# A graph network of two layers on one core: 22 of 98 output blocks taken through the first norm during the message stage

**Profiler page.** How to read it: one execution, slowest core, us unless ns; L and a number is a source line. 1 busy time by engine, 2 the same in 40 slices (tenths; PEclk the granted TensorE clock), 3 DMA queues, 4 the chain that set the end, 5 groups by cost and what they waited for, 6 DMA issues and landing times. The chain is left out here.

```text
span 5392.4 us, 86631 instructions
## 1 busy us (share of the span) xinstructions
PE 4017.2 (74%) x26830; PEld 2983.3 (55%) x26830; DVE 3813.5 (71%) x6389; ACT 3023.6 (56%) x5247; POOL 2561.7 (48%) x1586
## 2 busy tenths in 40 slices
PE   8133327887999999999999999976776555555553
PEld 6122224444677777777777777755665454555553
DVE  4111108998677777777777777766665489999998
ACT  1000003443566666666666666644443389999999
POOL 7167770000566666666666666658877600000000
PEclk9666669999999999999999999988778767677776
DMA  9955559997455555555555555545566579999997
GB/s 397 426 131 86 85 75 368 410 410 303 172 210 210 210 208 208 208 208 208 208 209 209 209 208 208 207 172 114 116 127 153 114 307 395 396 394 395 396 394 270
DMA packets 342604, 1312.22 MB, mean 243 GB/s; under 512 B 46066, under 2 KB 98034, under 8 KB 267194
## 3 DMA queue, kind: packets, MB, share of 16 engines
q1 hardware_dynamic: 198358, 873.99, 42.6%
q0 software_dynamic: 98752, 230.92, 18.1%
q10 hardware_dynamic: 45428, 206.53, 9.4%
HBM read 821.77 MB, written 489.49 MB: 243 GB/s over the span
## 5 line engine op out<-in xcount | busy, mean ns | idle before, releaser
L792 DVE TENSOR_TENSOR tl<-tf,th 128x512 f16<-128x512 f32 (+1 forms) x784 | 1054.9, 1401 | 266.7 <-ACT th L745 266.7
L863 POOL TENSOR_TENSOR usum<-usum,ub 128x1024 f32<-128x1024 f32 x196 | 643.9, 3285 | 667.8 <-DVE ub L805 667.7
L705 PE MATMUL pc<-w2h,th 128*128 128x256 f16 x3136 | 855.4, 273 | 1.4 <-DVE ub L805 1.4
L707 PE MATMUL pc<-w2h,tl 128*128 128x256 f16 x3136 | 855.4, 273 | 0.0
L706 PE MATMUL pc<-w2l,th 128*128 128x256 f16 x3136 | 855.3, 273 | 0.0
L757 ACT ACTIVATE sq<-ub 128x1024 f32<-128x1024 f32 x196 | 207.2, 1057 | 779.0 <-DVE ub L805 779.0
L1265 PE MATMUL wr<-ident,wt 128*128 128x128 f32 x1568 | 317.6, 369 | 437.8 <-ACT wt L1289 437.8
L742 ACT ACTIVATE tf<-pt,bias,scale 128x512 f32<-128x512 f32 (+1 forms) x784 | 612.1, 781 | 9.5 <-PE pt L695 9.5
L745 ACT ACTIVATE th<-pt,bias,scale 128x512 f16<-128x512 f32 (+1 forms) x784 | 616.1, 786 | 0.0
L396 PE MATMUL comb<-rows_x,sel 128*128 128x256 f32 x980 | 269.9, 440 | 456.1 <-DMA rows_x<-in_x,gsrc 300.3
L866 POOL TENSOR_TENSOR qsum<-qsum,sq 128x1024 f32<-128x1024 f32 x196 | 548.9, 2800 | 0.0
(11 more groups left out here) (181 smaller groups left out, 9732.8 us busy)
## 6 DMA issues: line engine op xcount, KB each, us to landing
agg<-zrows SPq DMA_DIRECT2D x198, 1024.0 KB, 9.7
xb<-in_x SPq DMA_DIRECT2D x195, 512.0 KB, 9.5
ab<-agg SPq DMA_DIRECT2D x195, 512.0 KB, 8.8
xc<-in_x SPq DMA_DIRECT2D x195, 512.0 KB, 4.6
ac<-agg SPq DMA_DIRECT2D x195, 512.0 KB, 5.6
ubuf<-ub ACTq DMA_DIRECT2D x195, 512.0 KB, 4.7
un<-ubuf SPq DMA_DIRECT2D x97, 1024.0 KB, 9.1
xn<-in_x SPq DMA_DIRECT2D x97, 1024.0 KB, 7.3
```

The costliest lines, as they stand in the source:

```text
L705: nc.tensor.matmul(o, th[s][:, k, c], w2h[:, k, :], start=(k == 0), stop=False)
L707: last = nc.tensor.matmul(o, tl[s][:, k, c], w2h[:, k, :], start=False, stop=(k == KH - 1))
L792: nc.vector.tensor_tensor(tl[s][:, m, 0:n], tf[:, m, 0:n], th[s][:, m, 0:n], ALU.subtract).then_inc(tl_ready, 1)
L863: nc.gpsimd.tensor_tensor(usum[0:P], usum[0:P], ub[s][0:P], ALU.add).then_inc(usum_done, 1)
```

**Starting point.**

| | before |
|---|---|
| device time, median of 3 | 5392.49 us (5388.11 to 5393.85) |
| the profiled execution | 5394.05 us, its span 5392.4 us |
| busy over the span | PE 4017.2, DVE 3813.5, ACT 3023.6, POOL 2561.7 us |
| message stage | from about 3640 to about 4320 us of the span |
| last stage | from about 4330 to the end |
| mean granted clock of PE | 0.861 of full speed |

**Computes.**

```python
# layer 0
agg = segment_sum(x[src], dst, N)
z   = (1 + eps_gin) * x + agg
t   = relu(batchnorm(z @ W1 + b1, g1, bt1))                     # statistics over all rows
u   = t @ W2 + b2 + x
h   = relu(batchnorm(u, g2, bt2))                               # statistics over all 100,000 rows
x1  = layernorm(x + h)                                          # over the 256 features of a row
# layer 1
msg = edge_weight * (x1 @ W.T)[dst]
out = layernorm(x1 + segment_sum(msg, src, N))
```

**Modification.** Of the 98 blocks of the last stage the first 22 (`NX`) now pass batch norm, relu, the add of `x` and the first norm inside the message stage, a quarter of a block for each group of edges, on groups 0 to 87 and a few behind them. The finished block `x1` is stored into `agg`, the table of the first layer, which nobody reads any more ("the dead table"). In the last stage these 22 are spread evenly among the 76 others: such a block loads `x1` in place of `x`, no `ubuf`, and goes straight to the second half. The loops of both stages are unrolled. With this come some smaller changes: the gathers of `ubuf` have a ring of six tiles (`URING`) in place of four and read their indices from `gdst` directly (the copies `picked` are gone), the targets of the adds have columns of their own in place of a ring, the statistics of the second batch norm are finished at the head of the message stage in place of the end of the main pass, and 5 blocks in place of 6 are loaded ahead of the last stage.

```diff
+NX = 22
+URING = 6
...
+        order, early_next, full_next = [], 0, NX
+        for i in range(NE + 1):
+            if (i * NX + (NE + 1) // 2) % (NE + 1) >= NE + 1 - NX:
+                order.append((early_next, None))
+                early_next += 1
+            else:
+                order.append((full_next, full_next - NX))
+                full_next += 1
+        x1v = row_blocks(agg, sh, EG)
...
@@ message stage, SP
+                def load_early(e):
+                    after(sp, f_ut, (e - EBUF + 1) * 4)
+                    load_u(sp, e, e)
+                    if e >= EBUF:
+                        sp.wait_ge(x1_stored[e % EBUF], loaded(e - EBUF))
+                    load_x(sp, e, e, xve)
...
+                for g in range(NG):
+                    load(g)
+                    if g % 4 == 0 and g // 4 + 2 < NX:
+                        load_early(g // 4 + 2)
...
@@ message stage, POOL
-                    pool.wait_ge(m_picked, g + 1)
+                    after(pool, m_y, g - URING + 1)
...
-                def both(g, slot, use):
-                    gather(g + 2, *back(slot, use, -2))
-                    add(g - 4, slot, use - 1)
-
-                for g in range(6):
-                    gather(g, g % ERING, g // ERING)
-                over(pool, 4, NG - 2, ERING, both)
-                for g in range(NG - 6, NG):
-                    add(g, g % ERING, g // ERING)
+                for g in range(URING):
+                    gather(g)
+                for g in range(NG):
+                    add(g)
+                    if g + URING < NG:
+                        gather(g + URING)
...
@@ message stage, DVE
+                def early_y(h):
+                    e, q = h // 4, h % 4
+                    dve.wait_ge(f_wr, h + 1)
+                    if q == 0:
+                        dve.wait_ge(xn_loaded[e % EBUF], loaded(e))
+                    y = xn[e % EBUF][:, 2 * q:2 * q + 2, :].rearrange("p g d -> p (g d)")
+                    nc.vector.tensor_tensor(y, fwr[:, :], y, ALU.add).then_inc(f_y, 1)
+
+                def early_stats(h):
+                    e, q = h // 4, h % 4
+                    dve.wait_ge(f_y, h + 1)
+                    last = nc.vector.bn_stats(fest[:, e % 2, q, :],
+                                              xn[e % EBUF][:, 2 * q:2 * q + 2, :].rearrange("p g d -> p d g"))
...
+                for g in range(NG):
+                    group(g, scales(g - 1) if g else [])
+                    late = []
+                    if g >= 6 and (g - 6) % 4 == 0 and (g - 6) // 4 < NX:
+                        late = early_inverse((g - 6) // 4)
+                        late.pop(0)()
+                    if 0 < g <= 4 * NX:
+                        early_y(g - 1)
+                        if late:
+                            late.pop(0)()
+                        early_stats(g - 1)
+                    for small in late:
+                        small()
...
@@ message stage, ACT
+                def early_relu(h):
+                    act.wait_ge(f_ut, h + 1)
+                    after(act, f_wr, h - 1)
+                    for j in range(KD):
+                        last = nc.scalar.activation(fwt[h % 2][:, j, :], fut[:, j * 256:(j + 1) * 256], ACT.Relu,
+                                                    bias=cols2[:, KD + j:KD + j + 1], scale=cols2[:, j:j + 1])
+                    last.then_inc(f_wt, 1)
...
+                def early_scaled(e, q):
+                    act.wait_ge(f_c, e * 4 + 4)
+                    for g in (2 * q, 2 * q + 1):
+                        last = nc.scalar.activation(xn[e % EBUF][:, g, :], xn[e % EBUF][:, g, :], ACT.Identity,
+                                                    scale=fers[:, e % 2, 0, g:g + 1])
...
+                def early_store(e):
+                    act.wait_ge(f_x1, e + 1)
+                    act.dma_start(block_of(x1v, e, 128), xn[e % EBUF][:, :, :].rearrange("p g d -> p (g d)")).then_inc(x1_stored[e % EBUF], 16)
...
@@ message stage, PE
+                def early_turn(h):
+                    e, q = h // 4, h % 4
+                    if q == 0:
+                        pe.wait_ge(un_loaded[e % EBUF], loaded(e))
+                    after(pe, f_wt, h)
+                    for j in range(KD):
+                        for r in range(2):
+                            last = nc.tensor.transpose(fut[:, j * 256 + r * 128:j * 256 + (r + 1) * 128],
+                                                       un[e % EBUF][:, 2 * q + r, j * 128:(j + 1) * 128], ident[:, :])
+                    last.then_inc(f_ut, 1)
+
+                def early_back(h):
+                    pe.wait_ge(f_wt, h + 1)
+                    after(pe, f_y, h)
+                    for r in range(2):
+                        for j in range(KD):
+                            last = nc.tensor.transpose(fwr[:, r * D + j * 128:r * D + (j + 1) * 128],
+                                                       fwt[h % 2][:, j, r * 128:(r + 1) * 128], ident[:, :])
+                    last.then_inc(f_wr, 1)
...
+                for g in range(NG + 3):
+                    if 0 <= g - 2 < NG:
+                        turn(g - 2)
+                    if g + 1 < NG:
+                        spread(g + 1)
+                    if 0 <= g - 3 < NG:
+                        combine(g - 3)
+                    if g < 4 * NX:
+                        early_turn(g)
+                    if 0 < g <= 4 * NX:
+                        early_back(g - 1)
...
@@ last stage, SP; PE, ACT and DVE skip the first half of a block whose f is None
+                for i in range(preloaded, NE + 1):
+                    b, f = order[i]
+                    if f is not None:
+                        after(sp, e_ut, (f - EBUF + 1) * 2)
+                        load_u(sp, b, NX + f)
+                    after(sp, e_v, (i - EBUF + 1) * 2)
+                    load_x(sp, b, NX + i, xve if f is not None else x1v)
```

More of the change, by code:

```diff
@@ L721, in _ @@
                 second(NB, NB % 2, TP)
[L723 to L732, removed]
             @block.scalar
@@ L907, in gnn @@
         mrs = sb("mrs", [128, 4, K], f32, ph)
+        fwt = [sb(f"fwt{s}", [128, KD, 256], f32, ph) for s in range(2)]
+        fest = sb("fest", [128, 2, EG // 2, 6], f32, ph)
+        fesd = sb("fesd", [128, 2, 2, EG], f32, ph)
+        fers = sb("fers", [128, 2, 2, EG], f32, ph)
         keyrow = [ps(f"mkeyrow{s}", 512, ph) for s in range(2)]
@@ L933, in gnn, with rows_of, load_u, load_x @@
         m_added = sem("m_added")
+        f_ut = sem("f_turned")
+        f_wt = sem("f_relu")
+        f_wr = sem("f_back")
+        f_y = sem("f_y")
+        f_s = sem("f_stats")
+        f_sd = sem("f_sd")
+        f_c = sem("f_small")
+        f_x1 = sem("f_x1")
+        x1_stored = [sem(f"x1_stored{s}") for s in range(EBUF)]
+        order, early_next, full_next = [], 0, NX
[6 more added lines that the diff above has]
+                full_next += 1
+        assert early_next == NX and order[-1] == (NE, NE - NX)
+        x1v = row_blocks(agg, sh, EG)
+        def rows_of(b):
+            return TE if b == NE else 128
+        def load_u(eng, b, n):
+            P = rows_of(b)
+            eng.dma_start(un[n % EBUF][0:P].rearrange("p g d -> p (g d)"), block_of(uve, b, P)).then_inc(un_loaded[n % EBUF], 16)
+        def load_x(eng, b, n, views):
+            P = rows_of(b)
+            eng.dma_start(xn[n % EBUF][0:P].rearrange("p g d -> p (g d)"), block_of(views, b, P)).then_inc(xn_loaded[n % EBUF], 16)
+        def loaded(n):
+            return (n // EBUF + 1) * 16
         with ph, nc.Block() as block:
@@ L937, in _, with load @@
             def _(sp):
-                def load(g, slot, use):
+                def load(g):
                     after(sp, m_msg, g - ERING + 1)
[L940 to L949, removed]
@@ new lines, in _ @@
+                for e in range(min(2, NX)):
+                    load_early(e)
+                done = 0
+                for g in range(NG):
+                    load(g)
+                    if g % 4 == 0 and g // 4 + 2 < NX:
+                        load_early(g // 4 + 2)
+                    if NX:
+                        upto_now = max(0, (g - 4 * NX + 12) // 4) if g >= 4 * NX else 0
+                    else:
+                        upto_now = max(0, (g - (NG - 6 * EBUF)) // 6 + 1)
+                    while done < min(upto_now, EBUF - 1 if NX else EBUF):
+                        load_position(done)
+                        done += 1
@@ L1066, in group @@
                     last.then_inc(m_s, 1)
-                    choose(g, slot)
-                    if aims:
-                        aim(g - 2, *back(slot, use, 2))
+                    choose(g)
+                    if g:
+                        aim(g - 1)
                     dve.wait_ge(m_s, g + 1)
@@ L1083, in _, with spread @@
                 for small in scales(NG - 1):
                     small()
-                for g in (NG - 2, NG - 1):
```

(177 more changed lines are left out.)

363 lines of the change are left out of this document (165 added, 198 removed).

**Effect.** Run time went up by 0.99%.

The kernel with the change takes 5446.65 us (median of 4 runs, 5443.82 to 5451.48), against 5393.17 us for the kernel before (4 runs, 5388.11 to 5397.36): 1.0099 times as long, with a 95% interval of 1.0087 to 1.0112. It is 53 us slower.

A forecast was written before the change was run, and what follows sets the result against it. ACT, never idle, was taken to bound the last stage, with DMA close beside it, and POOL to set most of the message stage's pace. 5392 - 95 + 70 = 5367 us, between 5300 and 5435.

The forecast's parts named there:

- the gain in the last stage: Last stage: 95 us won, taken between 138 us of ACT's work removed and 58 us of DMA time given back.
- 70 us lost in the message stage: Message stage: 88 groups with a quarter block added, each 0.8 us longer, so 70 us more.
- the work taken from it: Last stage: 22 blocks lose about 59% of ACT's work, 6.3 us each, 138 us in all.
- Bandwidth, my other bound: Last stage: DMA at share 1.00 and 395 GB/s; 23 MB fewer gives back only 58 us.
- The way to the other side: DMA binds last stage, only 55 us back; message-stage group grows to 8.4 us, 110 us more; 5447 us; chance of slower 0.28.
- the pace of a group: Message stage: a group, 7.14 us before and paced mostly by POOL, was expected to take 7.9 us.
- PE only just: Message stage: eight added transposes, 1.5 us on 4.9 busy at clock 0.78, just fit PE into 7.1 us a group.
- indirect transfers meet large ones: Message stage: indirect transfers meet the added large ones, 0.75 MB a group, 2 us of all DMA engines; no separate cost given.
- The deeper ring of gathers: Message stage: the deeper ring removes DVE's gather wait of 2.0 us a group, but POOL's own 6.8 us stay.
- the low clock: Message stage: PE, at a granted clock of 0.78, is slower where the clock is low; no separate cost given.

**Why the prediction was wrong.**

**The direction was wrong, and the step that failed is the size of the gain in the last stage.** The forecast was 5367 us, made of 95 us won in the last stage and 70 us lost in the message stage. Between the same marks of the two profiles the change won 41 us in the last stage, lost 85 in the message stage, and lost 5 ahead of it, which the forecast had at nothing. The terms were thus off by 54, 15 and 5 us, and the largest of the errors is the gain. The step behind it was that time taken from ACT, the engine without idle time, comes off the stage until the DMA engines bind.

**The last stage: it gave back 41 us, because ACT and DVE wait for each other around the light blocks** (those whose first half was done early). I took ACT as the bound, as it had no idle time, then the work taken from it (138 us by my estimate), and lowered that to 95 us for fear of the DMA engines. The work was counted well: ACT's busy time in the stage fell from 1040.8 to 907.6 us, by 133 us. But the stage fell only from 1069.8 to 1029.1 us; ACT stood idle for the rest. By the order of the loops a light block relieves ACT of relu one step earlier and of the first scaling one step later than it relieves DVE of add and statistics, and buffers of two tie the engines together, so in any one step one of the two has gained nothing. The trace shows 77 us of new waits on ACT in 800 us, all for scales made by DVE, and 80 us on DVE for ACT and PE, where it had 24. I had read that DVE stood at 870 us of 900, and did not ask whether its light step falls on the same step as ACT's. Moving one link of this chain, ACT's result one step later and nothing else, took 30 us off the whole kernel (5416 against 5447 us); placing the 22 light blocks in one run took 17 us off. How much of the 133 us a better order could bring back is open: with the result one step later the stage took 999 us, and ACT still waited 57 of 800 us for DVE.

**Bandwidth, my other bound, was no bound.** The way to the other side that I gave ended at 5447 us, almost the measured time, but by a wrong cause: it had the DMA engines hold the last stage at 395 GB/s. With a quarter of the stage's transfers left out the stage took 1028.6 us in place of 1029.1, at 275 GB/s and a share of 0.71. The Trainium skill, "Perfetto Trace Analysis", section "Identifying the Most-Contended Engine", warns that busy shares of the 16 DMA engines mislead. By that rule, the traces agree: a share of 0.98 and one of 0.71 gave the same pace. The same section would have the engine with the highest occupancy optimized first. Here that engine was ACT at 100%; it was relieved by 13%, and the stage became 4% shorter.

**The message stage: the pace of a group was forecast well (7.9 us, measured 8.0), its cause only in passing.** I had summed engine time, found that "PE only just" fits, and added that indirect transfers meet large ones. The second is the cause. Against the same kernel with no block taken early, the added engine work alone cost 4 us in the stage, the added transfers alone 69 us, both 89 us. It reaches the pace through one wait: an add into the table may start only when the previous pair has landed, and POOL stands still until then, with the next gathers behind it. This chain has little slack: with no gather between them one pair of adds started 6.43 us after the other, against 7.14 us for a whole group. In the kernel before POOL's gathers hid nearly all of that landing (0.3 us of wait a group); with the early blocks it is 1.3 us a group (97.3 us over the 75 groups that pass in 600 us), up to 8.3 us in one wait. The median landing of an add moved little (3.9 to 4.1 us): a few adds are hit hard, nearly all of them behind a pair of 1 MB loads, with 5.3 us for each pair. The price stood in the trace of the kernel before: each of the six pairs of loads in its message stage was followed by a wait of 3.5 to 4.3 us, 24.3 us in all. My estimate from these is 22 x 4.05 = 89 us for 22 more pairs, if each wait comes off the pace in full; the forecast had 70, and from another sum. The Trainium skill, "DMA: Bandwidth & Descriptors", section "Queues, rings and completion order", says that each DMA engine takes turns among the queues that have work for it, a packet at a time. The trace agrees in so far as small indirect transfers got through beside 1 MB loads but later, with the wait of 5.13 us behind two such loads as the example. It does not show the turns themselves.

**The deeper ring of gathers** was expected to remove DVE's wait of 2.0 us a group for its gather. It did not: 2.1 us were left, and the gathers are issued behind the waiting adds. With no block early, the unrolled kernel with its ring of six measured the same as the kernel before (1.0001 times, 0.9992 to 1.0011), though DVE no longer waited for landed adds there (69.3 us of 600 before); its wait for gathers was longer instead (235.4 us, it was 163.4).

**The main cause of the outcome:** the 22 early blocks cost 89 us in the message stage, 69 of them from their transfers alone and by way of adds that land later, and bring back only 41 us in the last stage, as ACT and DVE there wait for each other in place of using the time set free. Without the transfers, and otherwise the same work, the kernel took 5361.6 us, 35 us less than the kernel before, timed beside it (5396.2 us).

**What to carry to other kernels.**

When work is taken out of some steps of a pipeline over several engines, write down for each engine in which step it is relieved; where buffers of two tie the engines together, a step costs its slowest engine, and relief that falls on different steps can be mostly lost (here 133 us of work brought 41). A stage with idle engines and half-idle DMA engines is not free room: look for a chain of small transfers that wait for each other's landing, because large transfers put beside it lengthen exactly that. If the kernel already has a few large transfers there, read what follows each of them, and multiply. A high share of DMA time with no wait for a load anywhere need not be a bound, and the quick proof is to drop transfers and see the pace stay.

**What the runs showed of the hardware.**

- The DMA share stood at 0.98 to 1.00 both at 386 and at 399 GB/s, in stages whose pace was set by engines. 388 GB/s was no limit, as the same transfers ran at 399 GB/s after ACT's order was changed. When a quarter was left out, the median landing of an output store fell from 9.2 to 4.1 us and the stage did not get shorter.
- The mean granted clock of PE from 3700 to 4200 us lay between its two levels (1.2 and 2.4 GHz): 0.79 of full in the kernel before (1560 matmul records), 0.83 in the unrolled kernel with no block early (1562), 0.87 in the kernel after (1886), and 0.95 with the added work but no added transfers (2203). I had feared the low clock there; the added transposes came with a higher one.
- What a large transfer did to the indirect adds depended on what started with it. Behind a pair of 1 MB loads POOL waited 5.3 us for landed adds on average, behind a load and a store together 6.1 us, behind a load alone 2.0 us, and behind a store alone hardly ever (two waits of 1.2 us in 600 us).
- Two indirect adds of 128 rows each, waited for before the next two, took 6.4 to 6.6 us from one pair to the next (last pairs of the message stage, kernels before, after and with no block early) with no gather and no large transfer beside them.
